# A bias moved from the exponential into PSUM by a second fp32 matmul, a row maximum taken in pieces, and a transposed tile split in two

## What was changed

In the scan the column term `E2t` no longer goes through a transpose into `tmcols` and the bias of the two exponentials; one more fp32 matmul in each of the two groups adds it in PSUM. In the FFN the row maximum is taken after each GELU piece, and then over the 8 results; and the transposed tile `q16bT` becomes two tiles of half the width.

```diff
@@ prep_block
-                k.run("pe", lambda e: e.transpose(pj[1][0:128, 272:280], E2t.ap, idf[0:8, 0:8]),
-                      reads=[E2t, idf], writes=[pj[1]])
-                k.run("dve", lambda e: e.tensor_copy(out=tmcols[:, 40:48], in_=pj[1][0:128, 272:280]),
-                      reads=[pj[1]], writes=[tmcols])
@@ scan_block, m1grp
                         k.run("pe", lambda e: e.matmul(Cs, sel[:, 128 * h:128 * (h + 1)], E1t.ap,
                                                        start=True, stop=False),
                               reads=[sel, E1t], writes=[P], inc=False)
+                        k.run("pe", lambda e: e.matmul(Cs, E2t.ap, sel[:, 128 * h:128 * (h + 1)],
+                                                       start=False, stop=False),
+                              reads=[sel, E2t], writes=[P], inc=False)
                         k.run("pe", lambda e: e.matmul(Cs, idb.ap, lmS.ap, start=False, stop=True),
                               reads=[idb, lmS], writes=[P])
                     st.append(m1grp)
-                    st.append(lambda: k.run("act", lambda e: e.activation(out=M1_.ap, in_=Cs, func=AF.Exp,
-                                                                          bias=tmcols[:, 40 + h:41 + h],
-                                                                          scale=cc[:, 2:3]),
-                                            reads=[P, tmcols, cc], writes=[M1_]))
+                    st.append(lambda: k.run("act", lambda e: e.activation(out=M1_.ap, in_=Cs, func=AF.Exp),
+                                            reads=[P], writes=[M1_]))
@@ scan_block, m2grp (main only): the same matmul, put first, and the same exponential
...
@@ ffn_back, after each of the 8 GELU pieces
+                    k.run("dve", lambda e, n=n: e.tensor_reduce(out=stat[:, 8 + n:9 + n],
+                                                                in_=g1[:, 512 * n:512 * (n + 1)], axis=AXL.X,
+                                                                op=ALU.max, apply_absolute_value=True),
+                          reads=[g1], writes=[stat])
                     drain(nper)
-                k.run("dve", lambda e: e.tensor_reduce(out=stat[:, 5:6], in_=g1.ap, axis=AXL.X, op=ALU.max,
-                                                       apply_absolute_value=True), reads=[g1], writes=[stat])
+                k.run("dve", lambda e: e.tensor_reduce(out=stat[:, 5:6], in_=stat[:, 8:16], axis=AXL.X,
+                                                       op=ALU.max), reads=[stat], writes=[stat])
@@ ffn_back, chunk transposes and second product
                     k.dma("tq",
-                          q16bT.h[:, QCH * qc:QCH * (qc + 1)].rearrange("p (a b) -> p a b", b=128),
+                          q16bT_h[qc // 4].h[:, QCH * (qc % 4):QCH * (qc % 4 + 1)].rearrange(
+                              "p (a b) -> p a b", b=128),
                           q16b.h[:].rearrange("p (a b) -> p a b", b=128),
-                          reads=[q16b], writes=[q16bT], transpose=True)
+                          reads=[q16b], writes=[q16bT_h[qc // 4]], transpose=True)
...
                     for d in range(32):
+                        qt = q16bT_h[d // 16]
...
-                            p[:, 0:512], q16bT[:, 128 * d:128 * (d + 1)],
+                            p[:, 0:512], qt[:, 128 * (d % 16):128 * (d % 16 + 1)],
```

More of the change, by code:

```diff
@@ L424, in build_program @@
                     E3t=asb(f"E3t{i_}", [8, 128], F32),
-                    tmcols=asb(f"tmcols{i_}", [128, 48], F32),
+                    tmcols=asb(f"tmcols{i_}", [128, 40], F32),
                 )
@@ L735, in m2grp @@
                         def m2grp():
+                            k.run("pe", lambda e: e.matmul(Cs, E2t.ap, sel[:, 128 * h:128 * (h + 1)],
+                                                           start=True, stop=False),
+                                  reads=[sel, E2t], writes=[P], inc=False)
                             k.run("pe", lambda e: e.matmul(Cs, sel[:, 128 * h:128 * (h + 1)], E3t.ap,
-                                                           start=True, stop=False),
+                                                           start=False, stop=False),
                                   reads=[sel, E3t], writes=[P], inc=False)
@@ L741, in head_steps @@
                         st.append(m2grp)
[L742 to L745, removed]
+                        st.append(lambda: k.run("act", lambda e: e.activation(out=M2_.ap, in_=Cs, func=AF.Exp),
+                                                reads=[P], writes=[M2_]))
                         st.append(lambda: k.run("dve", lambda e: e.tensor_tensor(out=attnT_.ap, in0=B,
@@ L951, in build_program @@
             q16b = fsb("q16b", [128, QCH], F16)
-            q16bT = fsb("q16bT", [128, HF], F16)
+            q16bT_h = [fsb(f"q16bT{i}", [128, HF // 2], F16) for i in range(2)]
             invr_r = [fsb(f"invr{i}", [1, 128], BF16) for i in range(2)]
-            statf_r = [fsb(f"statf{i}", [128, 8], F32) for i in range(2)]
+            statf_r = [fsb(f"statf{i}", [128, 16], F32) for i in range(2)]
             otile_r = [fsb(f"otile{i}", [128, C], F32) for i in range(2)]
-            for t_ in (otile_r[0], otile_r[1], g1, xc, tq1, q16aT_r[0], q16aT_r[1], q16bT, q16a_r[0], q16a_r[1], tq2, q16b, invr_r[0], invr_r[1], statf_r[0], statf_r[1], qi1, qi2, xmf[0], xmf[1]):
+            for t_ in (otile_r[0], otile_r[1], g1, xc, tq1, q16aT_r[0], q16aT_r[1], q16bT_h[0], q16bT_h[1], q16a_r[0], q16a_r[1], tq2, q16b, invr_r[0], invr_r[1], statf_r[0], statf_r[1], qi1, qi2, xmf[0], xmf[1]):
                 k.run("dve", lambda e, t_=t_: e.memset(t_.ap, 0.0), writes=[t_])
@@ L1082, in ffn_back @@
                     for d in range(32):
-                        k.run("pe", lambda e, d=d, n=n, p=p: e.matmul(
-                            p[:, 0:512], q16bT[:, 128 * d:128 * (d + 1)],
+                        qt = q16bT_h[d // 16]
+                        k.run("pe", lambda e, d=d, n=n, p=p, qt=qt: e.matmul(
+                            p[:, 0:512], qt[:, 128 * (d % 16):128 * (d % 16 + 1)],
                             w2q[:, 1024 * d + 512 * n:1024 * d + 512 * (n + 1)],
                             start=(d == 0), stop=False),
-                            reads=[q16bT, w2q], writes=[p], inc=False)
+                            reads=[qt, w2q], writes=[p], inc=False)
                     k.run("pe", lambda e, n=n, p=p: e.matmul(
```

## The program it belongs to

```python
x = x + attn(layernorm(x))     # gated delta rule, 8 heads of 128, chunked
x = x + ffn(layernorm(x))      # 8-bit rows, ternary weights, 1024 -> 4096 -> 1024

# attention, per head and chunk (g: cumulated log decay)
decay = tril(exp(g[:, None] - g[None, :]))
tri   = tril((k * beta) @ k.T * decay, -1)
Tm    = inverse(eye + tri)
attn  = where(keep_low, q @ k.T * decay, 0)
v_n   = Tm @ (v * beta) - (Tm @ (k * beta * exp(g))) @ S
out   = (q * exp(g)) @ S + attn @ v_n
S     = S * exp(g_last) + (k * exp(g_last - g)).T @ v_n

# ffn
def bitlinear(x, W, b):
    x_scale = max(abs(x), axis=-1)
    xq = clip(round(x * (127 / x_scale)), -128, 127) * (x_scale / 127)
    return xq @ ternary(W).T + b
h = gelu(bitlinear(x, W1, b1))
y = bitlinear(h, W2, b2)
```

## Where the time went without the edit

| | |
|---|---|
| time, median of 2 runs | 12216.91 us (12214.5 to 12219.32) |
| profiled execution, its own time | 12216.3 us |
| profiled execution, span of the slowest core | 12214.6 us (all cores 12185.2 to 12214.6) |
| PE, PE weight load, DVE, ACT busy | 56%, 30%, 34%, 31% of the span |
| mean granted TensorE clock | 0.641 (both dies 0.640) |
| clock in two stretches of a main block, 8001.80 to 8005.59 and 8084.00 to 8087.00 us | 0.50, 1.00 |
| clock by stage: 400 to 3900, 3900 to 9350, 9400 to 12200 us | 0.60, 0.61, 0.69 |
| chain that ended last, by engine | PE 49%, DMA 15%, DVE 14%, ACT 11%, issue 10% |

### Profiler output for the unedited kernel

One profiled execution on the slowest core, in us unless ns is written; L12 is line 12 of the kernel. 1 busy time (PEld: TensorE's weight loads), 2 busy tenths in 40 slices (PEclk: granted clock), 3 DMA queues, 4 the chain that ended last, 5 costly groups with the idle time before them and its releaser, 6 DMA issues.

```text
span 12214.6 us, 164735 instructions; the slowest of 8 cores (12185.2 to 12214.6 us)
## 1 busy us (share of the span) xinstructions
PE 6797.1 (56%) x38480; PEld 3643.2 (30%) x38480; DVE 4114.5 (34%) x13473; ACT 3766.8 (31%) x10713; POOL 3.2 (0%) x9
## 2 busy tenths in 40 slices
PE   0066666666666655656656656656656344344444
PEld 0033333333333333333333333333333111111111
DVE  2333333333333333322333322333323433433433
ACT  1033333333333333333333333333333122222221
POOL 0000000000000000000000000000000000000000
PEclk9965555555555656666656666656665677676676
DMA  4400000000000000000000000000000211111111
GB/s 165 147 15 14 13 14 13 12 13 14 14 11 13 11 16 16 12 16 16 14 16 12 16 16 16 14 16 12 16 16 12 81 29 30 28 29 30 27 29 26
DMA packets 469525, 315.01 MB, mean 26 GB/s; under 512 B 444171, under 2 KB 444315, under 8 KB 464806
## 3 DMA queue, kind: packets, MB, share of 16 engines
q1 hardware_dynamic: 468022, 293.93, 8.9%
q0 software_dynamic: 624, 10.53, 0.5%
HBM read 155.53 MB, written 50.33 MB: 17 GB/s over the span
## 4 chain that ended last, share of the span: by engine, by line
PE 49%; DMA 15%; DVE 14%; ACT 11%; issue 10%; DVEq 1%; another core or an unknown queue 1%; ACTq 0%; SPq 0%
PE pj L512 8%; DMA q16bT<-q16b 5%; PE pj L589 5%; PE pj L1083 4%; PE pc L758 4%; DMA qkvT<-qkvF 3%; PE pj L1032 3%; PE pcv L758 2%; PE pst L758 2%; ACT junk L626 2%; DMA xlnT<-xln 2%; PE pc L721 2%; PE pj L900 2%; DVE q16b L1061 1%; DVE q16b L1059 1%
## 5 line engine op out<-in xcount | busy, mean ns | idle before, releaser
L512 PE MATMUL pj<-xlnT,wqkv_s 128*128 128x128 bf16 x10240 | 1073.4, 248 | 1146.5 <-DMA xlnT<-xln 1065.8
L512 PEld LDWEIGHTS pj<-xlnT,wqkv_s 128*128 128x128 bf16 x10240 | 769.4, 110 | 1429.5 <-issue 1331.5
L516 DVE CAST cvi<-pj 128x128 bf16<-128x128 f32 x1280 | 373.9, 292 | 1352.4 <-PE pj L512 1325.3
L589 PE MATMUL pj<-cvi,convd 128*128 128x128 bf16 x5120 | 713.5, 251 | 167.0 <-ACT qkvF L593 59.5
L1076 PE MATMUL pst<-idf_s,statf 128*1 128x128 f32 x32 | 11.9, 372 | 1277.6 <-DVE statf L1075 1277.6
L1032 PE MATMUL pj<-w1q_s,q16aT 128*128 128x512 f16 x2048 | 546.5, 415 | 161.3 <-ACT g L1040 159.3
L1083 PE MATMUL pj<-w2q_s,q16bT 128*128 128x512 f16 x2048 | 518.9, 418 | 57.3 <-DMA q16bT<-q16b 57.3
L589 PEld LDWEIGHTS pj<-cvi,convd 128*128 128x128 bf16 x5120 | 401.7, 105 | 462.8 <-issue 387.3
L763 ACT ACTIVATE Ck<-pc 128x128 bf16<-128x128 f32 x768 | 189.1, 277 | 1135.2 <-PE pc L758 1131.7
L1040 ACT ACTIVATE g<-pj,statf 128x512 f32<-128x512 f32 x256 | 175.9, 687 | 1083.5 <-PE pj L1037 1078.5
L1054 ACT ACTIVATE tq<-g,cc,statf 128x512 f32<-128x512 f32 x256 | 208.1, 813 | 895.4 <-DVE q16b L1059 722.1
(11 more groups left out here) (333 smaller groups left out, 13181.6 us busy)
## 6 DMA issues: line engine op xcount, KB each, us to landing
stg<-w1t SPq DMA_DIRECT2D x8, 4096.0 KB
stg<-w2t SPq DMA_DIRECT2D x8, 4096.0 KB
xt<-xp SPq DMA_DIRECT2D x32, 512.0 KB, 4.2
xt<-xm SPq DMA_DIRECT2D x32, 512.0 KB, 3.5
xmid<-xt SPq DMA_DIRECT2D x32, 512.0 KB, 2.6
xmf<-xmid SPq DMA_DIRECT2D x32, 512.0 KB, 4.0
out<-otile SPq DMA_DIRECT2D x32, 512.0 KB, 2.9
w1q<-qw SPq DMA_DIRECT2D x4, 2048.0 KB, 7.5
```

The lines of the kernel that those rows point to most:

```text
L512: k.run("pe", lambda e, r=r, d=d, p=p: e.matmul(p[:, 0:128], wqkv[:, 3088 * d + 128 * r:3088 * d + 128 * (r + 1)], xlnT[:, 128 * d:128 * ( ...
L516: k.run("dve", lambda e, r=r, p=p: e.tensor_copy(out=cvi[:, 131 * r + 3:131 * r + 131], in_=p[:, 0:128]), reads=[p], writes=[cvi])
L589: k.run("pe", lambda e, r=r, j=j, p=p: e.matmul(p[:, 0:128], convd[:, 128 * (4 * r + j):128 * (4 * r + j + 1)], cvi[:, 131 * r + j:131 * r ...
```

## Measured

New time over old: 1.0062, so slower.

The changed kernel takes 12295.0 us (median of 9 runs, 12284.6 to 12303.19), the kernel before 12220.29 us (8 runs, 12209.82 to 12227.4). The ratio is 1.0062, with a 95% interval of 1.0052 to 1.0073: 75 us slower.

The account below looks back on a forecast made before the run. TensorE's instruction queue was taken to pace the scan where the change touches it. 513 - 45 - 55 - 134 = +279 us gave 12,495 us, 2.3% more, range 12,390 to 12,580.

Parts of the forecast that it names:

- the price of the added matmuls: Scan decay groups: one added fp32 pair each, 640 at 0.72 us and 128 at 0.41 us, 513 us more.
- 45 us repaid by the clock: Head of the projections: the longer slow stretch should partly be repaid by work at full clock, 45 us off.
- 55 us from the scan's left-out work: Scan: sixth transpose and copy left out, 0.7 us 64 times, 45 us; exponentials without bias column perhaps 10 us.
- 134 us from the FFN: FFN, 32 blocks: row maximum by pieces saves 80 us, split transposed tile 54 us.
- The split tile: FFN: splitting the transposed tile removes the 1.69 us wait ahead of the second product, 54 us.
- The maximum: FFN: the 4.42 us maximum over 4,096 columns shrinks to a 512-column piece; 2.5 us saved per block, 80 us.
- the fear that GELU would be held up by the pieces: FFN: GELU waits for each maximum piece, sharing one tile, so only 2.5 of 4.42 us counted as saved.
- The forecast's own way to a smaller loss: First halves' added pairs (153 us) hidden in projection waits, FFN gives 170 us: about 12,380 us; chance of within 2% 0.40.

## Review

### Why the prediction was wrong

The forecast was 279 us more, a sum of the price of the added matmuls (513 us), less 45 us repaid by the clock, 55 us from the scan's left-out work and 134 us from the FFN. The way it moved came out right, and so did the two main causes: the added matmuls lie on the path, and the FFN gains take some of that back. The price was the term that failed. Three of the smaller terms were off too, and one was not in the sum.

**The main cause of the outcome.** The scan loses about 227 us and the FFN wins 155. With the scan's part of the change alone the kernel took 12441.8 us, 227 more than before; with the FFN's part as well, the FFN's blocks fell from 83.40 to 78.51 us in the trace, 32 times, and the whole is 75 us slower. The scan loses because each of the 768 decay groups got a second fp32 matmul of two passes, in stretches that TensorE's queue paces.

**The step that failed: 768 added pairs of passes at the price of a lone pair, 513 us.** The forecast read 0.72 us from the start of an fp32 pair to the start of the bf16 mask behind it, and charged that again for the added pair (0.41 us where the clock is full). In the changed kernel the two pairs together take 1.15 us, so the second costs 0.43 us at a granted clock of 0.50, and 0.22 us on the chain where the clock is 0.98. At these prices 640 pairs cost 275 us and 128 cost 28, 303 in all. The other 0.29 us of the lone pair is not the pair's own: it is paid where the stream goes from bf16 to fp32 and back. With the same matmuls, but the mask first in every second head, so that two heads' pairs form one run, the kernel took 12189.9 us, 25 less than the kernel before that ran beside it (12214.5 us), where the change was 75 more than its own: 99 us by the order alone. In that run a pair took 0.56 us at the entry, 0.43 in the middle and 0.62 at the exit.

The Trainium skill, "TensorE: Matmul & The Clock Gate", section "Weight-path perf modes", says that the fast weight load is used for 128 columns of a type other than fp32. The trace agrees in direction: at the low clock a load of the mask's bf16 weights took 102 ns (median), one of the fp32 weights 284 to 328 (medians by tile). That this makes the price of the two ends no run shows.

**A repayment by the clock, 45 us.** No row stood behind this term, and no repayment shows. With the left-out transpose and copy put back, which also restores the schedule of before, the changed kernel was 158 us slower than before, and with the FFN's 155 that makes 313 us for the added pairs and the shorter exponentials, next to the 303 that the pairs' own prices give. In that run a first half of an other-half block is 1.7 us longer than before, as four pairs at 0.43 us are, and one of an own block 3.1 us, where the eight pairs' prices give 2.6. The forecast had 513 - 45 = 468 us; of its error of 204 us this is 155.

**The left-out round trip and the shorter exponentials, 55 us.** The 0.7 us for one transpose and copy was right, but it counted in full only in own blocks. Putting them back, unread, with the schedule held, cost 25 us in time, and in the trace 17 us in the first halves of own blocks and 1 us in those of the other half, although the transpose was on the chain there too: 0.2 us of the 0.7 were left at the first state matmul. The exponentials fell from 456 to 276 ns, and ACT waited longer for TensorE instead. The Trainium skill, "ScalarE: Activation LUTs", section "What ACT_TABLE_LOAD costs", puts each operand that is read from a [128,1] column at about 93 ns. The trace agrees: two of them went, the bias and the scale, for 180 ns.

**A term that the forecast did not have: the interleaving quota, 58 us.** The scan takes a fixed number of preparation steps per round, the count of steps divided by 18. Two operations fewer, 485 instead of 487, turned 27 steps into 26 in own blocks. With 27 put back by hand the kernel took 12347.0 us, 132 more than the kernel before beside it, 58 more than the change lost. Part of it is one round of scan steps that had stood among the last decay exponentials, 2.19 us between two of them instead of 1.19. The rest was located in the first half's earlier part but not explained.

**The FFN, 134 us forecast, 155 measured.** Both mechanisms were right. The split tile gave 1.86 us per block instead of 1.69. The maximum gave 3.03 instead of 2.5: the fear that GELU would be held up by the pieces came true for only 0.42 us. A likely reason, not tested by itself, is that the next block's layer norm stood between the GELU pieces in both kernels: from the second piece to the third there were 8.51 us before and 8.35 in the changed kernel.

These sizes are differences between neighbouring runs, so 313 - 25 - 58 - 155 = 75 us adds up by construction; what was measured apart from them is the pairs' price in the trace, 303 against 313.

**The forecast's own way to a smaller loss** hid the added pairs of the first halves (153 us) and gave the FFN 170 us instead of 134. Its figures come to about 12,306 us and not to the 12,380 that it states. That 12,306 lies near the measured time is luck: in the first halves the pairs cost their full price, as the run with the transpose and copy put back shows.

### What to carry to other kernels

Read the price of one more instruction from neighbours of its own kind. Here the distance from an fp32 pair to the bf16 matmul behind it also held the cost of changing the kind, so a second pair was cheaper (0.43 us against 0.72), and putting like beside like was worth more (99 us) than the change lost. When steps are interleaved by a quota that is computed from their number, a change of two steps can shift the whole schedule; hold the quota fixed to see what the change itself does. An operation on the chain that ended last is worth its length only if the next path is at least as far behind: a round trip of 0.7 us on the chain gave 0.7 us in one half and 0.2 in the other. Stretches cut by stage and summed over the blocks showed in one table what the share of busy time hid.

### What the runs showed of the hardware that was not expected

- At the low clock (0.50, the 1.2 GHz level) an fp32 pair of 8 rows and 128 columns costs 0.43 us inside a run of fp32 and about 0.29 us more for entering and leaving it; at 0.98 the inner price is 0.22 us. Whether the ends cost because of the type or because of the 8 rows (the mask has 128), these runs do not separate.
- The weights of the second fp32 pair started loading at 6487.20 us, before the first pair's 0.79 us from 6486.82 were over (the ends of matmuls are modelled in the profile); before the load of the bf16 weights behind it the loads paused for 0.23 us.
- An activation (an exponential, from PSUM to bf16) over 128 columns took 276 ns without columns for bias and scale, and 456 ns with both.
